# State-space stage: the order of GpSimd's three products, and a wait for VectorE's masked product

**Profile.** The page is one execution under the profiler, slowest core; times in us unless marked ns, Lnnn a source line. Parts: engine busy times, 40 slices in busy tenths (PEclk is TensorE's granted clock), DMA queues, the critical chain, the costliest instruction groups (busy, mean ns, idle before and its releaser), DMA issues. The chain is left out here.

```text
span 1781.6 us, 30974 instructions
## 1 busy us (share of the span) xinstructions
PE 1324.0 (74%) x9787; PEld 892.5 (50%) x9851; DVE 1202.8 (68%) x3117; ACT 981.8 (55%) x2226; POOL 701.7 (39%) x746
## 2 busy tenths in 40 slices
PE   2377877348889988998898998863289888650984
PEld 1144444125566665665666665652156556440874
DVE  5788887567677777687777776732667878540674
ACT  4745554447676767666767677631543443450552
POOL 1367777433333332333333323300422222346465
PEclk9667777769999999999999999986578999755997
DMA  2000000201111111011111110101600000002320
GB/s 55 0 0 1 1 1 1 98 9 29 28 25 26 24 27 25 21 24 29 28 23 28 22 29 19 26 15 62 173 7 4 4 7 4 4 7 96 88 60 15
DMA packets 44496, 50.81 MB, mean 29 GB/s; under 512 B 21025, under 2 KB 32163, under 8 KB 44210
## 3 DMA queue, kind: packets, MB, share of 16 engines
q1 hardware_dynamic: 41554, 42.48, 9.4%
q0 software_dynamic: 2784, 6.35, 1.1%
HBM read 17.15 MB, written 11.97 MB: 16 GB/s over the span
## 5 line engine op out<-in xcount | busy, mean ns | idle before, releaser
L938 ACT ACTIVATE a_prob<-a_psS,a_nmax,a_rc 128x128 f32<-128x128 f32 x512 | 192.2, 456 | 123.5 <-DVE a_nmax L1095 121.2
L1023 POOL TENSOR_TENSOR a_qr<-a_cq,a_sq_rot 128x512 f32<-128x512 f32 x64 | 81.5, 1273 | 336.8 <-DVE a_sq_rot L1070 336.8
L773 PE MATMUL a_psA<-s_wqkv,a_hT 128*128 128x512 f32 x384 | 186.3, 622 | 18.1 <-issue 16.7
L1093 DVE TENSOR_REDUCE a_mraw<-a_psS 128x4 f32<-128x512 f32 x128 | 87.8, 686 | 101.1 <-PE a_psS L791 99.4
L773 PEld LDWEIGHTS a_psA<-s_wqkv,a_hT 128*128 128x128 f32 x384 | 70.1, 196 | 96.2 <-issue 94.4
L427 POOL TENSOR_TENSOR s_root<-s_ss,con_sb 128x4 f32<-128x4 f32 x104 | 104.7, 1007 | 31.6 <-DVE s_ss L384 28.5
L1026 POOL TENSOR_TENSOR a_ck<-a_ck,a_sk_rot 128x512 f32<-128x512 f32 x64 | 81.7, 1277 | 73.0 <-DVE a_sk_rot L1070 73.0
L520 PE MATMUL s_psY<-s_hC,con_sb 128*128 128x320 f32 x208 | 108.4, 624 | 1.2 <-POOL s_hC L434 1.2
L836 PE MATMUL a_psA<-a_v_skew,a_probT 128*64 128x65 f32 x1024 | 85.2, 226 | 30.6 <-issue 25.5
L867 PE MATMUL a_psT<-a_fnT,s_up 128*128 128x512 f32 x192 | 97.9, 634 | 12.3 <-issue 8.3
L474 ACT COPY s_Cs<-s_psC 128x320 f32<-128x320 f32 x104 | 44.2, 425 | 107.7 <-POOL s_hC L434 93.0
(11 more groups left out here) (295 smaller groups left out, 3840.6 us busy)
## 6 DMA issues: line engine op xcount, KB each, us to landing
a_v_skew<-a_v SPq DMA_DIRECT2D x112, 130.0 KB, 2.4
by_expert<-s_pad SPq DMA_DIRECT2D x1, 5050.5 KB, 29.0
e_blk<-by_expert SPq DMA_DIRECT2D x39, 129.5 KB, 2.2
s_wts<-ew SPq DMA_DIRECT2D x8, 515.0 KB, 7.9
a_ft<-y_tok SPq DMA_DIRECT2D x16, 128.0 KB
a_ft<-y_tok SPq DMA_DIRECT2D x16, 127.0 KB
s_wqkv<-wqkv SPq DMA_DIRECT2D x1, 1536.0 KB, 8.4
s_Cs<-s_xc SPq DMA_DIRECT2D x8, 128.0 KB, 2.2
```

What stands on the lines that cost most here:

```text
L773: pe.matmul(psA[:, i, :], h, w["wqkv"][:, layer(n), i, :], start=True, stop=True).then_inc(sem, 1)
L938: last = act.activation(prob[:, r, p, :], psS[:, r, p * P:(p + 1) * P], ACT.Exp, bias=nmax[:, r, p:p + 1], scale=rc[:, k % 4, h:h + 1])
L1023: pool.tensor_tensor(qr[:, :], cq[:, :], sq_rot[:, :], ALU.add).then_inc(S.qr, 1)
L1093: step(dve, dve.tensor_reduce(mraw[:, r, :], psS[:, r, :].rearrange("p (h c) -> p h c", h=PAIRS), AX.X, ALU.max, negate=True), S.mraw, 2 * ...
```

**Old kernel.**

| | before |
|---|---|
| time, median of 3 | 1779.52 us |
| lowest to highest | 1777.81 to 1786.59 us |
| profiled execution: its own time | 1783.38 us |
| profiled execution: span | 1781.6 us |
| TensorE busy | 1324.0 us (74%) |
| VectorE (DVE) busy | 1202.8 us (68%) |
| ScalarE (ACT) busy | 981.8 us (55%) |
| GpSimd (POOL) busy | 701.7 us (39%) |
| mean granted TensorE clock | 0.869 of full speed |

**Reference program.**

```python
zxbcdt = X @ W_in.T
z, xBC, dt = jnp.split(zxbcdt, [D_INNER, D_INNER + CONV_DIM], axis=-1)
dt = jax.nn.softplus(dt + dt_bias)
...
xBC = jax.nn.silu(xBC_c.transpose(0, 2, 1) + conv_b)     # causal convolution of 4 taps
x, Bm, Cm = jnp.split(xBC, [D_INNER, D_INNER + D_STATE], axis=-1)
dA = jnp.exp(dt * A)
dBx = jnp.einsum('blh,bln,blhp->blhpn', dt, Bm, xh)

def step(h, inp):
    dA_t, dBx_t, C_t = inp
    h = h * dA_t[:, :, None, None] + dBx_t
    y = jnp.einsum('bhpn,bn->bhp', h, C_t)
    return (h, y)
...
y = y * jax.nn.silu(z)
y = y * jax.lax.rsqrt(jnp.mean(y * y, axis=-1, keepdims=True) + EPS) * norm_w
return y @ W_out.T
```

**Patch.** GpSimd's order in iteration k was: decayed state of unit k (only for the second and third unit of a sequence), masked steps of unit k+2, gate of unit k. It becomes: gate of unit k, masked steps of unit k+2, decayed state of unit k+1 (under the same condition on that unit). Masked steps of unit k+2 also get a wait for S.M to reach k+2, that is, until VectorE has made M of unit k+1. No operation is added or taken away.

```diff
@@ -1488,6 +1488,7 @@
                 b, c = divmod(k, TILES)
                 pool.wait_ge(S.a, b + 1)
                 at_least(pool, S.seg, k - 1)
+                at_least(pool, S.M, k)
                 pool.tensor_tensor(R[:, k % 2, :, :], spread(tri[:, :], 1, SHEADS), spread(a[:, b, c, :], 2, P), ALU.mult).then_inc(S.R, 1)
 
             def decayed_state(k):
@@ -1504,12 +1505,12 @@
                 pool.tensor_tensor(yg[:, k % 2, :], y[:, :], zs[:, b % 2, c, :], ALU.mult).then_inc(S.yg, 1)
 
             for k in steps:
-                if is_unit(k) and k % TILES in (1, 2):
-                    decayed_state(k)
+                if is_unit(k):
+                    gate(k)
                 if is_unit(k + 2):
                     masked_steps(k + 2)
-                if is_unit(k):
-                    gate(k)
+                if is_unit(k + 1) and (k + 1) % TILES in (1, 2):
+                    decayed_state(k + 1)
 
         @block.vector
         def _(dve):
```

**Predicted.** The prediction took VectorE as nearly always at work in the state-space stage, with TensorE limiting part of the gain. Of M's 16.7 us, 63% or 10.5 us was to reach the time, forecast at 1768.5 us, range 1762 to 1777 us.

**Outcome.** The kernel now needs 0.61% less time.

| | before | changed |
|---|---|---|
| time, median of 20 | 1777.5 us | 1767.73 us |
| lowest to highest | 1775.05 to 1787.1 us | 1760.05 to 1775.81 us |
| profiled execution: its own time | 1783.38 us | 1760.83 us |
| VectorE busy in the profiled execution | 1202.8 us | 1184.7 us |

The ratio is 0.9939, with a 95% interval from 0.9924 to 0.9953: the changed kernel is faster by 0.61%, or 10.8 us (8.4 to 13.5 us) by the ratio; the two medians differ by 9.8 us. The predicted 1768.5 us is 0.8 us off the median. The two profiled executions differ by 22.6 us, twice as much. The profile before is one of the longer executions of its kernel and the profile after one of the shorter ones, so the profiles show where time went but not how much in the median. In the changed kernel's runs the time follows TensorE's mean granted clock: 1760.05 us at 0.875 of full speed, 1775.81 us at 0.862.

The account below looks back on a forecast made before the run.

Parts of the forecast that it names:

- M is locked out while GpSimd works: State-space stage: VectorE's M takes 0.69 us alone but 1.78 us beside GpSimd's decayed state and masked steps, all SBUF only.
- at most 16.7 us come off: State-space stage: M's 38.8 us for 32 units, less 32 x 0.69 us, bounds what M can give back.
- 63% of it reach the path: One sequence of four units: M gives back 2.7 us, 1.7 us reach the chain; of 16.7 us, 10.5 us.
- at the end of a sequence the chain goes through ScalarE's exponential: End of a sequence: the chain was said to run through ScalarE's exponential, among the limits on M's gain; no separate size.
- the masked steps still come in time: GpSimd's masked steps (1.03 us) would end some 1.1 us after M; TensorE wants them 1.74 us after M.
- The way to the other side: Units without convolution: later GpSimd products cost 0.3 us in each of 32, no M gain, 1789 us; slower by over 0.5%: 0.05.

**Why the prediction was right in its sum, and which link it had wrong.**

**The main cause.** VectorE's masked product M took 38.8 us for 32 units before and takes 22.2 us now, because GpSimd's masked steps no longer run beside it. Of these 16.6 us, 10.8 us (8.4 to 13.5) reached the time. When 17.2 us of plain VectorE work were put back in the units where M had been long, GpSimd still kept away, the time came back to 1775.47 us, 0.21% (0.01 to 0.40%) below before. When the new order was kept and only the wait for M taken out, M rose to 32.5 us and the time to 1773.52 us.

**That M is locked out while GpSimd works: right.** Before, M took 1.78 us in 12 units, 1.21 us in 7 and 0.69 us in 13; now it takes 0.69 us in all 32. It ended 0.55 us after the last GpSimd product (1408.71 us against 1408.16 us), and in the kernel with the new order but without the wait 0.54 us after it, whether two products had held it up or one: that is most of its own 0.69 us, so it had stood still for nearly all of the overlap and not run slowly. The Trainium skill, "SBUF — State Buffer", section "SBUF: two separate sides", says that VectorE and GpSimd share one port pair under an exclusive lock that is held for a whole instruction, and that a VectorE product with two SBUF inputs takes it against a GpSimd product that reads SBUF. The trace agrees by these 0.54 and 0.55 us. The convolution reads one operand from PSUM, and its steps take 749 ns on average in both profiles, though GpSimd's masked steps (R) and decayed state (sm) now run beside them. The Trainium skill also says there that whichever of the two starts first gets the pair. By the recorded starts M (1406.93 us) was ahead of R (1407.13 us), and yet R went first and M waited for it as well; whether the record or the rule is off is not shown here.

**That at most 16.7 us come off: right,** 16.6 us did.

**That 63% of it reach the path, by 1.7 us of 2.7 us in a sequence: right in kind, low at full clock, and close in the median in part by luck.** At full clock a sequence went from 29.96 us to 27.98 us, so 1.98 us of the 2.7 us arrived, 73%. From the start of one M to the next, the four steps of a sequence were 8.43, 7.55, 7.54 and 6.44 us, and are 8.55, 6.48, 6.63 and 6.32 us. The two steps that begin with a 1.78 us M gave back 1.07 and 0.91 us of their 1.09 us each. The last one, which leads into the next sequence, gave back 0.12 us of its 0.52 us, and the first one, whose M was never long, became 0.12 us longer. I had let TensorE take more of the middle steps than it did, hence 1.7 us instead of 1.98 us. Seven sequences at full clock would give 13.9 us by this estimate, and the measured gain is 10.8 us. What took the rest is not shown. TensorE's clock, for which the prediction has no term, is the likely cause: the changed kernel's runs go from 1760.05 us at a mean clock of 0.875 to 1775.81 us at 0.862, and one fall to 1.2 GHz cost 1.47 us in a sequence of the changed kernel (29.45 us against 27.98 us) and 1.05 us in one of before. The two profiles can't tell how much the clock took in the median, as they favour the change, with six falls before and two after. So a share that was too low at full clock met a loss that the sum did not count. The forecast was also 0.5 us below its own sum, which gives 1779.52 - 10.5 = 1769.0 us.

**That at the end of a sequence the chain goes through ScalarE's exponential: wrong.** The exponential was ready 0.23 us before M began (1414.60 us against 1414.83 us), and 0.36 us before it in the kernel before (1428.11 us against 1428.47 us), so the rows that this step named did not show it either. The chain there goes through ScalarE's gates, for which TensorE waits 0.63 us, and TensorE's transposes, for which VectorE then waits 1.91 us before its product Xdt. VectorE comes earlier and waits longer (1.40 us at the same place before), which is where most of that unit's 0.52 us went.

**That the masked steps still come in time: right.** They end 1.22 us after M (1397.31 us against 1396.09 us) and TensorE takes them up 2.4 us after M; no wait of TensorE for them stands in the trace.

**The way to the other side, later products that hold up the units without a convolution: it did not come true.** It would have taken 0.3 us in each of 32 units; the trace shows one wait of VectorE for the decayed state, 1.6 us, in the last sequence, where nothing is convolved. VectorE's small product au at the start of a sequence, both of whose operands lie in SBUF, now meets the masked steps, and takes 311 ns instead of 175 ns, 1 us in seven.

**What was more than needed.** The new order is not what brings the gain: the wait alone, in the old order, gave 1761.1 us (ratio 0.9902, 0.9871 to 0.9934), and the masked steps alone behind M, with the decayed state ahead of it, 1763.97 us (0.9905, 0.9867 to 0.9942). With the wait alone another 5.7 us of VectorE's time go, at its product Xs, which the later gate no longer holds up, and a sequence at full clock stays at 27.99 us.

**What stays open.** It is not known why the clock falls 6 times, between the first sequence and the last, in each of the profiles of the kernel before, of the new order without the wait and of the put-back work, and only twice in those of the changed kernel and of the two other kernels with M nearly free. Filling TensorE's waits for M in the kernel before (14.4 us of them became 4.5 us) left 6 falls, which speaks against those waits as the cause. How much of the median's gain is fewer falls is open as well; that VectorE's time counts by itself is shown at full clock, where the put-back work made a sequence 29.53 us long instead of 27.86 us. One profile of each kernel can't tell whether the count is a matter of the kernel or of the execution.

**What to carry to other kernels.**

When two engines hold each other up, look for an operation whose duration has several values in one stage: its shortest can be its own time (here 0.69 us), and the rest waiting that the trace books as busy (here up to 1.09 us). A semaphore wait that moves the other engine's work beside operations that it doesn't disturb (here those with an operand in PSUM) cost nothing that shows here, because that engine had slack; GpSimd was busy for 8.2 us of the 28 us of a sequence. Then count how much of the freed time the next limit lets through: here the first 6.3 us off M gave 5.9 us, all 16.6 us gave 10.8 us, and a further 5.7 us off Xs gave a sequence nothing.

**What the runs showed of the hardware that was not expected.**

Which side yields is not always the same. With the decayed state and then the masked steps back to back, as before, M was passed over between them and waited for both (1.78 us). With the masked steps ahead of the decayed state (the new order without the wait), M took its turn after the first and the decayed state waited for M (1.06 us instead of 0.61 us).

TensorE's granted clock came back to 2.4 GHz and fell again at much the same place of a sequence, in most cases within 3 us after the first M of the next one began, mostly shortly behind a wait of TensorE of about 1.17 us for ScalarE's copy of the input. That wait alone does not decide it: it stands in six sequences of the changed kernel (1.18 us each), and one of its two falls comes behind it. A fall mostly lasted 3 to 7 us.
